# A recurrent mixing layer on eight cores: ScalarE's row work moved ahead of the first normalisation, a semaphore of its own for one weight, six warm-up turns for five

## The edit

Several edits, all in the head of the kernel. The blocks of the own tile are shared out anew: VectorE has blocks 0, 1 and the edges (before: 0 and the edges), ScalarE block 2 (before: 2 and 3), GpSimd block 3 (before: 1). ScalarE's row work and table load stand ahead of its normalisation. The turns of the own tile no longer wait for the edge block; the turns of the edges wait for it. `w_c1` has a semaphore of its own, and the other three coupling weights are waited for ahead of `layer2(0)`. The warm-up loop runs 6 times.

```diff
--- before.py
+++ after.py
@@ -27,8 +27,8 @@
 OTHERS = tuple(range(1, CORES))
 
 
-LN_VECTOR = {0: (0, 4), 1: (0,)}
-LN_SCALAR = {0: (2, 3), 1: (2, 3)}
+LN_VECTOR = {0: (0, 1, 4), 1: (0,)}
+LN_SCALAR = {0: (2,), 1: (2, 3)}
 EDGES = 4
 
 POOL_V = (2, 4, 6)
@@ -173,13 +173,14 @@
 
         ps = ctx.enter_context(nc.psum_tensor("ps", [P, 8, TN], F32))
         NET_BANK = 6
-        WARM_UP = 5
+        WARM_UP = 6
         PAIR_A, PAIR_B, PAIR_C = 0, 2, 4
 
 
         s_vec = sem("vec_loaded")
         s_edge = sem("edges_loaded")
         s_row = sem("decay_row_loaded")
+        s_wc1 = sem("first_coupling_weights_loaded")
         s_wc = sem("coupling_weights_loaded")
         s_wg = sem("global_weights_loaded")
         s_wk = sem("k_weights_loaded")
@@ -362,7 +363,7 @@
                 sp.dma_start(x_all[:, 0, 2 * h:2 * h + 2, :], x_tiles[PREFIX, :, 2 * h:2 * h + 2, :]
                              ).then_inc(s_x0[h], 16)
             load_x(1)
-            sp.dma_start(w_c1[:, :, :], by_row(cn_w1)).then_inc(s_wc, 16)
+            sp.dma_start(w_c1[:, :, :], by_row(cn_w1)).then_inc(s_wc1, 16)
             sp.dma_start(w_kvr[:, 0, :, :], by_row(wk_t)).then_inc(s_wk, 16)
             load_x(2)
             sp.dma_start(w_c2[:, :, :], by_row(cn_w2)).then_inc(s_wc, 16)
@@ -538,13 +539,13 @@
             S.preload_act_table_set(EXP_LN_SET)
             act.wait_ge(s_vec, 16)
             S.activation(decay_pos[:, :], vecs[:, DECAY:DECAY + M], ACT.Exp).then_inc(s_decay, 1)
-            normalise(0)
             act.wait_ge(s_row, 16)
             S.activation(row_exp, row_raw, ACT.Exp).then_inc(s_rowx, 1)
             S.preload_act_table(ACT.Gelu)
             S.copy(w_dist, row_raw).then_inc(s_wdist, 1)
             act.wait_ge(s_rowx, 1)
             S.copy(row_high, row_exp).then_inc(s_rows, 1)
+            normalise(0)
 
 
             for m in range(M):
@@ -973,7 +974,8 @@
                         nc.tensor.transpose(ps[:, PAIR_A + m, k * P:(k + 1) * P], ident[:, :], ident[:, :])
 
             def transpose_x(n):
-                pe.wait_ge(s_xn_v, sum(len(ln_vector(i)) for i in range(n + 1)))
+
+                pe.wait_ge(s_xn_v, sum(len(ln_vector(i)) for i in range(n + 1)) - (n == 0))
                 pe.wait_ge(s_xn_p, sum(len(ln_pool(i)) for i in range(n + 1)))
                 pe.wait_ge(s_xn_s, sum(len(ln_scalar(i)) for i in range(n + 1)))
                 for m in range(M):
@@ -987,6 +989,7 @@
                     last.then_inc(s_xt, 1)
 
             def transpose_edges():
+                pe.wait_ge(s_xn_v, len(ln_vector(0)))
                 for m in range(M):
                     last = nc.tensor.transpose(ps[:, NET_BANK + 1, m * NE:(m + 1) * NE],
                                                xn_edge[0:NE, m * P:(m + 1) * P], ident[0:NE, 0:NE])
@@ -1050,7 +1053,7 @@
 
             def layer1(c, chunks=range(M)):
                 if c == 0:
-                    pe.wait_ge(s_wc, 16 * 4)
+                    pe.wait_ge(s_wc1, 16)
 
                     if 1 in chunks:
                         pe.wait_ge(s_es, 1)
@@ -1066,6 +1069,8 @@
                     last.then_inc(s_h1, 1)
 
             def layer2(c):
+                if c == 0:
+                    pe.wait_ge(s_wc, 16 * 3)
                 pe.wait_ge(s_g1, M * (c + 1))
                 for k in range(M):
                     last = mm(ps[:, NET_BANK, :], w_c2[:, k, :], h1[:, k, :], start=(k == 0), stop=(k == M - 1))
```

## What the kernel has to compute

```python
xn = layernorm(x)                                   # over the 256 channels
# time mixing with the token before, three projections, a stabilised scan over tokens
xk, xv, xr = [xn * mix + shifted(xn) * (1 - mix) for mix in (mix_k, mix_v, mix_r)]
k, v, r = xk @ Wk.T, xv @ Wv.T, xr @ Wr.T
s = (sigmoid(r) * wkv(time_decay, time_first, k, v)) @ Wo.T
# a small network on xn, three cycles
gf = global_net(xn.mean(axis=1))
out = xn
for _ in range(3):
    tf = sigmoid(gelu(gelu(gelu(out @ w1 + b1) @ w2 + b2) @ w3 + b3) @ w4 + b4)
    out = out + (0.1 + adaptive_range * (0.7 * gf + 0.3 * tf - 0.5) * 2) * twist(out)
return x + s * silu(out)
```

## Baseline

| | before |
|---|---|
| time, median of 3 | 129.50 us (129.39 to 129.66) |
| the profiled execution | 129.8 us |
| its span on the slowest core | 128.0 us (cores 126.7 to 128.0) |
| mean granted TensorE clock, by core | 0.952 to 0.959 |
| busy: PE, DVE, ACT, POOL | 108.2, 91.3, 75.8, 40.5 us |

### Profiler output for the unedited kernel

How to read it: one execution, slowest core, us unless ns; L and a number is a source line. 1 busy time by engine, 2 the same in 40 slices (tenths; PEclk the granted TensorE clock), 3 DMA queues, 4 the chain that set the end, 5 groups by cost and what they waited for, 6 DMA issues and landing times.

```text
span 128.0 us, 1256 instructions; the slowest of 8 cores (126.7 to 128.0 us)
## 1 busy us (share of the span) xinstructions
PE 108.2 (85%) x332; PEld 53.9 (42%) x332; DVE 91.3 (71%) x208; ACT 75.8 (59%) x138; POOL 40.5 (32%) x75
## 2 busy tenths in 40 slices
PE   2994599999999959987879999995999995999900
PEld 2983245354465535525364444442344441424200
DVE  0247099986369798553958099999999999626991
ACT  0308978889667979797959042996230299216030
POOL 5256659869970799041000600000000000000030
PEclk9999779999999999999975699999999999999998
DMA  2899999500000000000000000000000040000004
GB/s 69 196 269 336 271 267 301 162 0 5 5 0 0 0 0 0 0 0 0 0 0 0 0 0 5 0 0 0 3 0 0 0 164 0 0 0 0 0 0 164
DMA packets 7404, 7.09 MB, mean 55 GB/s; under 512 B 787, under 2 KB 6883, under 8 KB 7398
## 3 DMA queue, kind: packets, MB, share of 16 engines
q1 hardware_dynamic: 7216, 6.98, 18.6%
q10 hardware_dynamic: 182, 0.05, 0.3%
HBM read 6.50 MB, written 0.52 MB: 55 GB/s over the span
## 4 chain that ended last, share of the span: by engine, by line
PE 54%; ACT 23%; DVE 9%; issue 6%; DMA 4%; POOL 2%; SPq 0%; DVEq 0%; ACTq 0%; POOLq 0%
PE ps L998 18%; PE ps L1025 15%; PE ps L985 5%; PE ps L1071 5%; PE ps L1064 4%; DMA x_all<-x 4%; PE ps L1022 2%; ACT weight L517 2%; ACT mixed L618 2%; ACT h L497 2%; ACT x_all L488 2%; DVE prev_v L786 2%; ACT weight L489 2%; ACT xn_stage L477 2%; PE ps L1085 1%
## 5 line engine op out<-in xcount | busy, mean ns | idle before, releaser
L998 PE MATMUL ps<-x_all,w_kvr 128*128 128x512 f32 x64 | 29.4, 599 | 0.0
L1025 PE MATMUL ps<-mixed,w_kvr 128*128 128x512 f32 x56 | 29.0, 643 | 0.0
L998 PEld LDWEIGHTS ps<-x_all,w_kvr 128*128 128x128 f32 x64 | 11.8, 190 | 14.8 <-issue 14.8
L461 POOL TENSOR_TENSOR h<-h,x_all 128x512 f32<-128x512 f32 x1 | 1.3, 1266 | 50.9 <-DVE h L961 50.9
L701 DVE SCALAR_TENSOR_TENSOR mixed<-ps,vecs,weight 128x512 f32<-128x512 f32 x14 | 10.5, 749 | 8.4 <-ACT weight L489 8.3
L1025 PEld LDWEIGHTS ps<-mixed,w_kvr 128*128 128x128 f32 x56 | 11.7, 210 | 10.8 <-issue 8.6
L665 DVE BATCH_NORM_STATS2 stats<-x_all 128x6 f32<-128x256 f32 x32 | 11.3, 414 | 5.6 <-DMA x_all<-x 5.6
L485 ACT ACTIVATE prev_v<-ps,one_minus 128x512 f32<-128x512 f32 x14 | 9.7, 690 | 6.0 <-PE ps L985 5.9
L711 DVE TENSOR_REDUCE neg_o<-ps 128x2 f32<-128x1024 f32 x7 | 8.5, 1216 | 6.3 <-PE ps L1025 6.3
L415 POOL TENSOR_SCALAR xn_stage<-x_all,neg_mean,rstd 128x256 f32<-128x256 f32 x20 | 12.7, 644 | 0.7 <-PE ps L985 0.7
L985 PE MATMUL ps<-ident,xn_stage 128*128 128x128 f32 x64 | 8.6, 276 | 4.9 <-ACT xn_stage L477 4.6
(11 more groups left out here) (141 smaller groups left out, 169.0 us busy)
## 6 DMA issues: line engine op xcount, KB each, us to landing
x_all<-x SPq DMA_DIRECT2D x7, 512.0 KB, 9.7
x_all<-x SPq DMA_DIRECT2D x2, 256.0 KB, 4.3
x_all<-x_own_t SPq DMA_DIRECT2D x1, 512.0 KB, 3.2
out<-h SPq DMA_DIRECT2D x2, 256.0 KB, 2.1
w_c<-cn_w SPq DMA_DIRECT2D x1, 256.0 KB, 7.9
w_kvr<-wk_t SPq DMA_DIRECT2D x1, 256.0 KB, 8.1
w_kvr<-wv_t SPq DMA_DIRECT2D x1, 256.0 KB, 9.1
w_kvr<-wr_t SPq DMA_DIRECT2D x1, 256.0 KB, 4.2
```

The source lines that it names most:

```text
L998: last = mm(ps[:, pair + m, :], w_kvr[:, w, k, m * P:(m + 1) * P], src[:, k, :], start=(k == 0), stop=(k == M - 1))
L1025: last = mm(ps[:, k_pair(n) + m, :], w_kvr[:, 0, k, columns], mixed[:, ring(n, 0), k, :], start=False, stop=(k == M - 1))
```

## A guess before measuring

ScalarE's list was taken to bound the kernel where the change acts; 2.0 us from the earlier store plus 0.65 us from a vanished wait made 2.65, and 129.5 - 2.6 = 126.9 us, range 125.8 to 128.2.

## Timing with the edit

Faster: a run takes 0.7% less time than it did.

| | before | changed |
|---|---|---|
| ratio of the times | 1 | 0.993, 95% interval 0.9904 to 0.9955 |
| time | 129.5 us | 128.6 us (129.5 x 0.993) |
| the profiled execution, and its span on the slowest core | 129.8, 128.0 us | 129.78, 127.9 us |
| spans of the eight cores | 126.7 to 128.0 us | 122.9 to 127.9 us |

The ratio leaves out 11 of the changed kernel's 20 runs as disturbed, five at 137 to 139 us with cores at a mean clock near 0.82 and six at 129.05 to 130.52 us, of which the profiled execution (129.78 us) is one, though its slowest cores have a mean clock (0.956) like that of the slowest in the nine runs kept (0.950 to 0.964); with the six counted in, the median is 129.03 us, against 129.54 for the kernel before beside them.

A forecast was written before the change was run, and what follows sets the result against it.

The forecast's parts named there:

- the change puts the row work into the idle 5.78 us: Head, ScalarE's list: row work fills the 5.78 us it idles before normalising its blocks of the own tile.
- the sixth turn: TensorE's warm-up loop: a sixth turn closes most of TensorE's gap, so the full clock is expected.
- half of the layer's 5.35 us: First coupling layer on TensorE: at the full clock instead of 0.50, half of its 5.35 us comes back.
- the sum: ScalarE's second gelu ends near 17.8 instead of 20.4 us: 2.0 + 0.65 = 2.65 us, carried to the end.
- one wait of ScalarE: ScalarE's 0.65 us wait for the first coupling layer goes; its 0.75 us wait for GpSimd's tile 1 shift stays.
- an earlier store to `xt_own`: Store of the normalised own tile starts near 11.5 instead of 13.52 us, 2.0 us earlier; nothing later catches the shift.
- The rival: Sixth turn leaves the clock unchanged, tile 2 holds VectorE, a later stage half-clocks longer: 129.6 us; chance of the same 0.04.

## Afterwards

### Why the prediction was wrong: the load it did not ask about

The forecast was 126.9 us, 2.6 us faster; the change gave 0.9 us (ratio 0.993, interval 0.9904 to 0.9955). The direction was right, the size a third.

**The main cause.** The change makes ScalarE wait for the load of the decay row before it normalises its block of the own tile, and that load lands when the idle time is nearly over: the row work started at 7.4 us on the best core and at 9.1 to 9.9 us on five of eight. 2.35 us of row work follow, so the own tile was turned at 12.2 to 12.9 us on those five, TensorE had idled 2.0 to 2.7 us after six warm-up turns, and the granted clock fell to 0.50, which is 1.2 GHz, in the first coupling layer: 5.2 to 5.4 us for 3.7. The slowest of eight cores is the time, so three quick cores (122.9, 122.9 and 125.4 us, against 125.7 to 127.9) changed little. With the row work freed of the load (on zeros, the decay and distance values left out) the kernel took 126.54 us (ratio 0.9826, clear of the changed kernel's interval). With the load nearly as late but TensorE kept busy by eight warm-up turns no core's layer ran at half clock in the profiled execution, and the kernel took 126.97 us (0.987, an interval of 0.9795 to 0.9945 that overlaps the changed kernel's).

**The step that failed first** was "the change puts the row work into the idle 5.78 us". Before, the row's first reader ran at 11.19 us on the profiled core (9.75 on the earliest), behind ScalarE's normalisations:

```profile
11.19 0.40 ACT L543 ACTIVATE rows<-rows 65x256 f32<-65x256 f32 x1
```

So nobody waited for the load, and its landing stood in no row. All that the profile gave was an issue at 1.7 us and a reader that found it there. The idle time and the work were both real; that the work could be done in it was an assumption.

**The half clock.** The forecast had the sixth turn close most of TensorE's gap and the clock stay full. The loop did end later (10.0 to 10.8 us, for 8.6 to 9.7 before), but the full clock held on three cores and missed on five, for the same reason: the turns of the own tile, forecast for about 10.9 us, came up to 2 us later. What the full clock gives back was oversized: half of the layer's 5.35 us, 2.7, was expected, and 5.37 us became 3.67, which is 1.7; the sum counted only 0.65 us of it, one wait of ScalarE. The Trainium skill, page "TensorE: Matmul & The Clock Gate", Part 1, says that a hardware block grants the array half or full clock by how busy it has lately been; the granted clocks of 0.50 and 1.00 here agree with the two levels. The gap ahead of the turns does not alone decide it: with only ScalarE's order put back, three cores with gaps of 0.2 to 0.5 us there still ran the layer in 5.37 us, having idled 1.44 us again behind the turns, while a fourth, with 0.27 and 1.44 us, ran it in 3.67. Which core keeps the clock is thus not settled by the idle times alone.

**The arrival was priced wrongly too.** The sum counted an earlier store to `xt_own` one for one, 2.0 us, arguing that full engines behind it carry a shift on. Two cores at equal clock, one with the row work freed of the load and one with eight warm-up turns, were 1.61 us apart at the store, 0.07 us apart at the turns of tile 3, and ended at 123.3 and 123.2 us: GpSimd's and VectorE's lists bring tile 1 at 13.6 us either way. The other profiled cores bear this out, with one condition. On the 14 cores whose first layer ran at full clock and whose clock stayed there from 62 to 100 us, the span follows the moment at which GpSimd computes tile 1's 1/deviation (11.99 us goes with a span of 122.6, 13.18 with 123.8), and the store, anywhere from 10.98 to 13.14, doesn't order them. On the 14 cores whose layer ran at half clock and whose mean clock was 0.89 from 62 to 78 us, it follows the end of that layer instead (18.2 us goes with a span of 124.8, 19.6 with 126.2, 21.2 with 127.8). So an earlier arrival is worth about one for one while the half clock makes that layer the later of the two paths, and next to nothing at full clock, which the sum expected together with it. This is read across cores; no run moved tile 1's path by itself. That 126.9 us was nearly reached by eight warm-up turns, with the store no earlier than 12.1 us, is partly luck: fewer us of arrival, more of clock.

**The slowest core was taken for all.** On the profiled core of before, the store ended the wait of the first layer; on five of the other seven it was the coupling weights' load, up to 3.02 us of idle TensorE, here on core 0:

```profile
14.34 5.35 PE L1064 MATMUL ps<-xt_own,w_c 128*128 128x512 f32 x8 [3.02 <-DMA w_c<-cn_w]
```

The split semaphore can act on those. Whether it earned the 0.7 per cent stays open: with all weights waited for, two runs took 128.74 and 129.22 us, the same as the kernel before beside them (128.79 to 129.12). The new order did not earn it by itself: alone in the kernel before, it took 129.63 and 129.92 us in its quickest runs, beside 129.09 (ratio 1.0147, 1.0048 to 1.0247).

**The rival** in the forecast, that a later stage falls to the half clock for longer and gives everything back, is partly seen. Before, all eight cores had such a stretch: from 62 to 78 us the mean clock was 0.79 on four and 0.89 on three, and the eighth fell behind 78 us. In the changed kernel six had one: 0.79 on three, 0.89 on two, and one behind 78 us. So it did not get longer. But it did not go either, and it is not cheap. Core 7 kept the full clock in the head and got tile 1's 1/deviation at 12.44 us, near core 3's 12.22, yet it ended at 125.4 us for 122.9:

```profile
62.00:78.00 16.00, 15.34 (x32) 7.41 (x33) 10.86 (x22) 7.55 (x18) 2.17 (x1) 0.79 0.00 1
```

That is over 2 us, more than the 1.7 us by which the half clock lengthens the first layer, and the two slowest cores, at 127.9 us, had both. No core in the profiles of the six experiments stood at 0.79 in this stretch, so a part of what the quicker kernels gained may lie there; no run isolated it.

### What to carry to other kernels

Before work is moved into an engine's idle time, ask when its input lands, not only when the engine is free: a load that nobody waits for had no landing time in this profile, only an upper bound, the start of its first reader, and that bound is to be taken on the earliest core and compared with the idle time. Work with a late input, put ahead of work on the critical path in an in-order list, turns the load into a new wait. And on eight cores read the head of each of them: the time is the slowest one's, and a change that gives three cores the full clock and leaves five at half shows mostly as spread. Price an earlier arrival only as far as the next path that ends in the same place: here tile 1's normalisation, which the store does not move.

### What the runs showed of the hardware

The 9 KB row load, issued at 1.74 us on ScalarE's own queue, had landed between 7.4 and 9.9 us, while `vecs` (20.5 KB, the same queue, issued at 0.73) took 2.9 to 3.7 us; two loads of 256 KB and one of 512 KB were issued on SyncE's queue up to then. The Trainium skill, page "DMA: Bandwidth & Descriptors", section "Queues, rings and completion order", says that each DMA engine goes round the queues packet by packet and that completion is not first in, first out within an issuing engine's queue. No run here shows either: the three small loads of ScalarE's queue were in by the order of their issue, and what the row load stood behind is not seen. Nor was an earlier issue tried.

Whether TensorE keeps the full clock in the head changes from core to core. In one execution of one kernel, cores that waited 1.2 and 1.4 us kept the full clock and cores that waited 2.0 to 2.7 us lost it, and with five warm-up turns and the new order four cores with gaps of 1.8 to 2.7 us kept it. The price was 1.7 us in the layer (5.37 to 3.67).
